# The sum of the output product into X moved behind the next iteration's two bias sums, in three attention layers

## The edit

In the layers with an output product, iteration i of VectorE no longer ends with the sum for batch i-1. It does the sum for batch i-2 instead, directly behind `add_bias(0)` and `add_bias(1)`. An extra call behind the last iteration does the sum for batch 15. The count that the sum waits for on `qo_done` is the same one for each batch. TensorE's program is unchanged: in iteration i it still waits until `resid_done` counts i-1, which is the sum of batch i-2. Layer 1 (no `oproj`) keeps its order.

```diff
-                    def residual(k=i - 1):
+                    def residual(k):
                         if oproj:
-                            dve.wait_ge(qo_done, qo_count(i))
+                            dve.wait_ge(qo_done, qo_count(k + 1))
                             dve.wait_ge(bo_added, k + 1)
                             nc.vector.tensor_tensor(row(X, k), row(X, k), half_b, ALU.add).then_inc(resid_done, 1)
                         else:
...
                     if now:
                         add_bias(0)
                         add_bias(1)
+                    if oproj and inside(i, -2):
+                        residual(i - 2)
                     if out:
                         divide()
...
                     if now:
                         maximum(3)
-                    if out:
-                        residual()
+                    if out and not oproj:
+                        residual(i - 1)
                 body(dve, run)
+                if oproj:
+                    run(LAST + 2, 1)
```

## What the kernel has to compute

```python
def proj_split(x):
    y = x @ Wq + bq
    return y.reshape(B, -1, H, hd).transpose(0, 2, 1, 3)
qh, kh, vh = (proj_split(q), proj_split(k), proj_split(v))
scores = jnp.einsum('bhqd,bhkd->bhqk', qh, kh) / scale
...
scores = scores * mask - jnp.asarray(NEG_BIG, scores.dtype) * (1.0 - mask)
weights = jax.nn.softmax(scores, axis=-1)
attn = jnp.einsum('bhqk,bhkd->bhqd', weights, vh)
concat = attn.transpose(0, 2, 1, 3).reshape(B, S, D)
return concat @ Wo + bo
...
x = x + _L0_xattn_ref(ctx_1024, ctx_1024, _layernorm(x, axis=-1), mask_Bx1xSxS2_ik1, L0_xattn_W_out, L0_xattn_b_out)
...
x = x + _L2_xattn_ref(_layernorm(x, axis=-1), ctx_1024, ctx_1024, L2_xattn_Wq, L2_xattn_bq, L2_xattn_Wo, L2_xattn_bo)
...
x = x + _L3_xattn_ref(_layernorm(x, axis=-1), ctx_1024, ctx_1024, mask_Bx1x1xS2_ik0, ...)
```

## Baseline

| what | value |
|---|---|
| time, median of 3 (lowest to highest) | 1849.76 us (1848.16 to 1858.77) |
| the profiled execution: its time, its span | 1855.2 us, 1853.5 us |
| busy: PE / DVE / ACT / POOL | 1208.6 / 1036.7 / 671.0 / 634.1 us |
| granted TensorE clock, mean of the span | 0.804 |
| the sum into X (L405) | x48, first start 50.7 us, last 1352.0 us |
| loop of layer 0, stretch 34 to 145 us | PE busy 95.28 of 111.00 us, clock 1.00 |
| loop of layer 2, stretch 900 to 1040 us | PE busy 129.90 of 140.00 us, clock 0.98 |
| loop of layer 3, stretch 1205 to 1330 us | PE busy 116.57 of 125.00 us, clock 1.00 |

### One profiled run, no edit

One profiled execution on the slowest core, in us unless ns is written; L12 is line 12 of the kernel. 1 busy time (PEld: TensorE's weight loads), 2 busy tenths in 40 slices (PEclk: granted clock), 3 DMA queues, 4 the chain that ended last, 5 costly groups with the idle time before them and its releaser, 6 DMA issues. The chain is left out here.

```text
span 1853.5 us, 31848 instructions
## 1 busy us (share of the span) xinstructions
PE 1208.6 (65%) x8232; PEld 880.8 (48%) x8233; DVE 1036.7 (56%) x2504; ACT 671.0 (36%) x1337; POOL 634.1 (34%) x800
## 2 busy tenths in 40 slices
PE   3885347998138749517799856599942478888600
PEld 2654235776125524216577545377642235777500
DVE  4775243332769845974577533577736744555443
ACT  2773003332138836461365511265620012333200
POOL 3772004220837601300344311244500004555375
PEclk9997558999569969759799966699965578999855
DMA  3110532221211000001000000200018002444433
GB/s 100 35 34 18 196 110 61 65 63 42 82 40 38 26 1 0 0 1 29 15 15 14 4 11 1 63 16 11 9 42 334 35 17 73 130 127 119 105 101 119
DMA packets 79191, 106.52 MB, mean 57 GB/s; under 512 B 15011, under 2 KB 66060, under 8 KB 77708
## 3 DMA queue, kind: packets, MB, share of 16 engines
q1 hardware_dynamic: 61244, 45.58, 7.9%
q0 software_dynamic: 11136, 30.42, 6.4%
q10 hardware_dynamic: 6736, 29.62, 4.0%
HBM read 81.46 MB, written 24.12 MB: 57 GB/s over the span
## 5 line engine op out<-in xcount | busy, mean ns | idle before, releaser
L342 POOL TENSOR_TENSOR a_t<-a_t,a_mx 128x512 f32<-128x512 f32 x256 | 267.7, 1051 | 241.5 <-DVE a_mx L360 229.2
L354 DVE TENSOR_TENSOR a_t<-a_ps,a_bias 128x512 f32<-128x512 f32 x256 | 169.2, 681 | 43.5 <-PE a_ps L504 42.2
L1400 PE MATMUL f_re_ps<-f_w_in,f_re_xT 128*128 x544 | 188.2, 471 | 0.0
L443 ACT ACTIVATE a_pT<-a_ps 128x512 f32<-128x512 f32 x256 | 152.2, 594 | 84.0 <-PE a_ps L515 83.6
L360 DVE TENSOR_REDUCE a_mx<-a_t 128x4 f32<-128x512 f32 x256 | 170.0, 675 | 0.0
L451 ACT ACTIVATE a_p<-a_t 128x512 f32<-128x512 f32 x256 | 161.1, 630 | 3.9 <-POOL a_t L342 3.6
L515 PE MATMUL a_ps<-ident,a_p 128*128 128x128 f32 x1024 | 153.2, 283 | 0.0
L1288 POOL DMA_INDIRECT f_re_xg<-f_rows_in,f_re_index x136 | 131.8, 969 | 55.9 <-issue 55.4
L1409 PE MATMUL f_re_ps<-f_w_out,f_re_hT 128*128 x512 | 135.4, 385 | 0.0
L1334 DVE TENSOR_TENSOR f_re_hin<-f_re_ps,f_bias 128x256 f32<-128x256 f32 (+1 forms) x136 | 68.4, 503 | 117.3 <-PE f_re_ps L1400 112.6
L515 PEld LDWEIGHTS a_ps<-ident,a_p 128*128 128x128 f32 x1024 | 114.6, 143 | 30.4 <-issue 27.4
(11 more groups left out here) (292 smaller groups left out, 2296.0 us busy)
## 6 DMA issues: line engine op xcount, KB each, us to landing
f_rows_out<-f_re_y SPq DMA_DIRECT2D x136, 128.0 KB, 1.7
f_w_out<-in_L_w ACTq DMA_DIRECT2D x16, 512.0 KB, 15.9
f_w_in<-in_L_w ACTq DMA_DIRECT2D x8, 1024.0 KB, 21.6
a_kM<-in_ctxT SPq DMA_DIRECT2D x256, 16.0 KB, 1.6
a_vraw<-in_ctx SPq DMA_DIRECT2D x32, 128.0 KB, 2.1
f_rows_in<-f_np_xn SPq DMA_DIRECT2D x16, 256.0 KB, 2.2
f_w_in<-in_L_w ACTq DMA_DIRECT2D x8, 512.0 KB, 14.2
a_cT<-in_ctxT SPq DMA_DIRECT2D x64, 64.0 KB, 1.8
```

The source lines that it names most:

```text
L342: nc.gpsimd.tensor_tensor(tc_, tc_, mx[:, c, :].unsqueeze(2).to_broadcast([P, T4, P]), ALU.subtract)\
L354: nc.vector.tensor_tensor(t_sb[:, c, :].rearrange("p (t s) -> p t s", t=T4), ps_s[:, c, :].rearrange("p (t s) -> p t s", t=T4), b.unsqueez ...
L443: nc.scalar.activation(pT[:, c % 2, :, :], ps_t[c % 2].rearrange("p (t s) -> p t s", t=T4), ACT.Copy)\
L1400: last = nc.tensor.matmul(PS[:, 2 + u, 0:FG], xT[:, u, d, :], w_in[:, one(expert(1)), d, :].rearrange("p o n -> p (o n)"), start=(d == 0), ...
```

## Timing with the edit

Run time went up by 2.4%.

| | before | changed |
|---|---|---|
| time, median | 1850.96 us (4 runs, 1848.16 to 1858.77) | 1898.18 us (4 runs, 1893.92 to 1900.82) |
| ratio to before, 95% interval | 1 | 1.0244 (1.0215 to 1.0273), slower |
| profiled execution: time, span | 1855.2 us, 1853.5 us | 1900.82 us, 1899.1 us |
| busy: PE / DVE / ACT / POOL | 1208.6 / 1036.7 / 671.0 / 634.1 us | 1218.6 / 1037.3 / 671.3 / 633.5 us |
| granted clock, mean of the span | 0.804 | 0.804 |

The kernel is 47 us slower with the same work: VectorE, ScalarE and GpSimd are busy for the same time within 0.6 us.

A forecast was written before the change was run, and what follows sets the result against it. The prediction took TensorE, busy nearly all of the loop, to set the pace in layers 2 and 3. It summed 1849.8 + 38 (24 delays of 1.58) - 1 (layer 0) = 1887 us, range 1878 to 1895.

The forecast's parts named there:

- the main step of the prediction: Layers 2 and 3: the sum, moved behind two bias sums, delays TensorE's next key projection each iteration by 1.58 us.
- The size of the delay: Layers 2 and 3: key projection starts 1.58 us later in 24 iterations, 12 in each layer, 38 us in all.
- Layer 0: Layer 0's loop: division behind the bias sums waits for TensorE's back transposes, which wait for ScalarE; 0 to 2 us gained.
- The clock: Loops of layers 2 and 3: TensorE falls from some 93% to 80% busy, clock expected to stay at its upper level.

## Review

### Why the main step of the prediction held and the time still fell outside the range

**Main cause, as forecast.** In attention layers 2 and 3 TensorE may not start an iteration's key projection before VectorE has read the last output product out of the other half of the same PSUM bank. Before, VectorE did that in a gap while TensorE computed scores. The change puts it behind two bias sums, which themselves wait for those scores, so TensorE stood idle for 1.3 to 1.7 us in each of 24 iterations, which alone makes the two loops 38 us longer, of a loss of 47 us. With the bank half read out in the old place (a copy to SBUF) and only the sum into X left in the new place, the kernel took 1854.12 us, as before (ratio 1.0012, 0.9988 to 1.0036), against 1894.12 us with the change on the same chip. With the sum behind one bias sum instead of two it took 1875.85 us, and an iteration was 1.00 us longer than before instead of 1.60. So the loss goes with the number of bias sums ahead of the release, and not with VectorE's order.

Why the wait is there at all, though the key projection writes other columns than the sum reads: the Trainium skill's page PSUM — Partial Sum Buffer, section PSUM bank collisions raise a hardware error, says that two engines must be guarded by bank and quadrant of partitions, not by address, because a matmul's write collides with VectorE's access at other columns of the bank. No run here took the wait away, so none shows it.

**The size of the delay: right in the mean, in part by luck.** The prediction worked out 1.58 us an iteration (two bias sums of 1.29 us, 0.32 for the sum, 0.14 for the semaphore, against a start straight behind TensorE's own work) and 24 of them, 38 us. With TensorE's idle time filled by transposes that nobody reads, so that the clock stayed up, the two loops were 38.3 us longer than before: 1.60 us an iteration. The prediction had one figure for all iterations, read from one of the kind with the later bias sums. There the key projection came 1.68 us later in layer 2, since the release took 0.23 us instead of 0.14; in the other kind of iteration it came 1.40 us later, and in layer 3 it was 1.78 and 1.51 us. That the mean of these is 1.60 us is closer than the working could promise. All 24 count, since everything that releases the next bias sums stands behind the key projection on TensorE.

**Layer 0: right.** It was to give 0 to 2 us, since the division behind the early bias sums waits for TensorE, which waits for ScalarE. From the first bias sum to the first normalisation of the next layer it took 144.3 us before (31.0 to 175.3) and 144.1 us after (29.8 to 173.9), one profiled execution of each. VectorE's wait of 1.67 us for the output product became one of 1.20 us for the back transposes.

**The clock: the step that failed.** The prediction said that TensorE falls from 93% to 80% busy in these loops and that the clock stays at its upper level. It gave no row for that, and so put the term at nothing. The busy share was nearly right (115.82 of 141.70 us, 82%). The clock was not: in five of the 24 iterations it was granted at 0.5 (1.2 of 2.4 GHz) for 3.4 us, over the matmuls right behind TensorE's wait. In one of the five these took 1.92 us for the key projection instead of 1.16, 1.06 for the back transposes instead of 0.60, and 1.55 for the value projection instead of 1.03. Those iterations lasted 13.1 to 13.5 us beside 11.35 to 11.8 for the others. In total that was 8.1 us of the profiled execution's 45.6, and 6.4 us when the changed kernel ran again with four falls. The kernel with that filler, with the same wait and the same iterations but TensorE busy in it, had no fall, and neither had the kernel with one bias sum ahead of the release, whose TensorE was busy for 112.59 of 131.20 us (86%) and waited 0.7 to 1.1 us at a time. Why the clock fell in some of the 24 iterations and not in the others is not shown. The Trainium skill's page TensorE: Matmul & The Clock Gate, section HAM oscillation — how this bites in real kernels, tells of a matmul loop that falls to the low clock in every round, because a wait for a DMA recurs in each. Here the recurring wait is for VectorE, and the clock fell in four or five rounds of 24.

**The account.** 1850.96 + 38.3 + about 8 = 1897 us, against 1898.18 measured. With the clock left out, the forecast of 1887 us came out 11 us short, 3 us beyond its range; without the 8 us of the clock the time would have been 1890 us, inside the range. The other 3 us are 1.2 us in the median of the kernel before (1849.8 in the prediction's sum), 0.8 us in layer 0 and remainders below 1 us. A second measurement of the changed kernel, 1894.12 us with 1853.42 us for the kernel before, lies within the range, by a margin smaller than the spread of either kernel's runs.

**What else moves.** The profiled spans outside the two loops add up to 1613.8 us before and 1613.0 us after, but to 1603.8 us in a second profile of the changed kernel. Most of that lies in one stretch, from layer 2's last query copy to layer 3's first, and it goes with the clock granted there. The same 388 matmuls took 139.4 us before at a mean clock of 0.64, 138.1 us at 0.66 in the first profile of the changed kernel, and 130.6 us at 0.71 in that second one. The three other kernels fall in line: 136.6 us at 0.67 with the bank half copied out in the old place, 134.5 us at 0.68 with the sum behind one bias sum, and 134.0 us at 0.69 with the filled wait. What sets the clock there is not shown. These differences are as large as the clock term in the loops, so a term of 8 us is read from the iterations and not from whole times.

### What to carry to other kernels

Before an instruction is moved, look at what its completion releases. A sum of 0.41 us with no urgent result was the release of a bank that the busiest engine wrote next, and what counted was the work put ahead of it (0.60 us a bias sum), not its own length. If such a sum is to move, split it: read the shared buffer out in the old gap, and do the rest later, which cost nothing that could be measured here (1854.12 us against 1853.42). And where a change lets a nearly full TensorE stand idle once in each iteration, the delay has to be given a second term for the clock, as a range: here about 1.6 us for each fall, with four or five falls in 24 iterations that wait 1.3 to 1.7 us, and none in 24 that wait 0.7 to 1.1 us.

### What the hardware showed unexpectedly

- The clock fell in a loop whose longest idle stretch of TensorE is 1.3 to 1.7 us, for 3.4 us at a time, and not in every iteration with the same wait. In the kernel before, without that wait, it did not fall in these loops.
- Eight of the nine falls in the two profiles came behind the longer of the two alternating waits (1.6 us in layer 2, 1.7 in layer 3), which occurs in 24 of their 48 iterations. The ninth, at 1342.8 us, came behind a wait of 1.44 us, in the iteration directly after one with a fall. Behind the other 23 of the shorter waits (1.3 to 1.5 us) the clock stayed up.
- The granted clock and the matmul durations tell the same. The five slow key projections begin at 970.50, 1018.31, 1281.19, 1329.39 and 1342.41 us, and the falls at 970.7, 1018.5, 1281.3, 1329.1 and 1342.8 us, within 0.4 us of them. A mean over the whole loop hardly shows such falls (0.98 and 0.96); the odd long iterations do.
